# Chunk scores over all 128 rows in a linear-attention layer, and value products by feature with spread reciprocals in a wedge-attention layer

**Profile.** One profiled execution on the slowest core, in us unless ns is written; L12 is line 12 of the kernel. 1 busy time (PEld: TensorE's weight loads), 2 busy tenths in 40 slices (PEclk: granted clock), 3 DMA queues, 4 the chain that ended last, 5 costly groups with the idle time before them and its releaser, 6 DMA issues. The chain is left out here.

```text
span 3310.2 us, 33970 instructions
## 1 busy us (share of the span) xinstructions
PE 2674.6 (81%) x12536; PEld 1656.6 (50%) x12536; DVE 1684.8 (51%) x3451; ACT 1378.1 (42%) x1853; POOL 459.3 (14%) x411
## 2 busy tenths in 40 slices
PE   2888888865888888879994887784688888887998
PEld 1656666542333333355562545453366666665655
DVE  3455555534556665616432778785544444532222
ACT  2333333311555555612223565551366666661121
POOL 0111111110000000000463132232201111000000
PEclk9788888876999999969896989987799989997999
DMA  2000000005333332140246111111200000001000
GB/s 66 7 13 13 13 13 13 7 7 140 54 59 61 63 66 52 27 139 4 52 64 136 52 52 65 39 69 44 57 13 26 26 26 26 13 7 64 13 19 20
DMA packets 126037, 140.94 MB, mean 43 GB/s; under 512 B 38752, under 2 KB 108656, under 8 KB 125872
## 3 DMA queue, kind: packets, MB, share of 16 engines
q1 hardware_dynamic: 113968, 124.07, 13.9%
q0 software_dynamic: 11904, 14.69, 2.7%
HBM read 77.89 MB, written 35.39 MB: 34 GB/s over the span
## 5 line engine op out<-in xcount | busy, mean ns | idle before, releaser
L929 DVE TENSOR_REDUCE xattn_tops<-region 128x2 f32<-128x1024 f32 x256 | 305.6, 1219 | 146.1 <-PE region L735 146.0
L867 ACT ACTIVATE xattn_probs<-region 128x1024 f32<-128x1024 f32 x256 | 256.1, 1022 | 154.1 <-PE region L724 153.3
L2107 PE MATMUL region<-psi_fT 128*128 128x512 f32 x512 | 245.5, 624 | 21.7 <-DVE psi_low L2341 21.1
L122 PE MATMUL region<-gla_xT,weights_even 128*128 128x512 f32 (+1 forms) x416 | 221.0, 687 | 26.7 <-ACT gla_xT L214 26.7
L724 PE MATMUL region<-xattn_qs,xattn_ks 49*128 49x512 f32 x512 | 125.6, 492 | 85.9 <-DVE xattn_tops L929 54.8
L122 PE MATMUL region<-mamba_xT,weights_odd 128*128 128x512 f32 x320 | 169.5, 681 | 5.1 <-DVE mamba_xh L1904 5.1
L2107 PEld LDWEIGHTS region<-psi_fT 128*128 128x128 f32 x512 | 97.1, 200 | 125.4 <-issue 100.6
L122 PEld LDWEIGHTS region<-gla_xT,weights_even 128*128 128x128 f32 (+1 forms) x416 | 82.8, 208 | 151.0 <-issue 119.3
L2128 PE MATMUL region<-psi_ctxv,psi_pT 128*128 128x65 f32 x1024 | 137.4, 300 | 20.8 <-issue 19.4
L2128 PEld LDWEIGHTS region<-psi_ctxv,psi_pT 128*128 128x128 f32 x1024 | 136.3, 216 | 30.0 <-issue 30.0
L751 PE MATMUL region<-xattn_probs,xattn_va 128*32 128x512 f32 x1024 | 144.0, 630 | 1.1 <-ACT xattn_o_T L895 1.1
(11 more groups left out here) (493 smaller groups left out, 5430.4 us busy)
## 6 DMA issues: line engine op xcount, KB each, us to landing
weights_even<-mamba_cs SPq DMA_DIRECT2D x32, 512.0 KB, 4.8
xattn_qs<-xattn_qhi SPq DMA_DIRECT2D x128, 64.0 KB, 2.3
xattn_ks<-xattn_khi SPq DMA_DIRECT2D x128, 64.0 KB, 2.3
moe_sums<-moe_picked SPq DMA_DIRECT2D x9, 512.0 KB, 7.8
gla_x<-in_x SPq DMA_DIRECT2D x8, 512.0 KB, 3.8
x_after_gla<-gla_res SPq DMA_DIRECT2D x8, 512.0 KB, 2.9
xattn_ctxT<-in_ctxT SPq DMA_DIRECT2D x8, 512.0 KB, 4.1
xattn_x<-x_after_gla SPq DMA_DIRECT2D x8, 512.0 KB, 4.1
```

The source lines that it names most:

```text
L122: last = st.nc.tensor.matmul(o[0:m, i, :], w[:, c, col + i * P:col + i * P + m], rhs[:, c, :], start=c == 0, stop=c == kc - 1)
L867: A_(probs[:, p % 3, a, :, :], st.region(f"k{v}")[:], ACT.Exp).then_inc(st.emptying(f"k{v}"), 1)
L929: V.tensor_reduce(tops[:, n % 2, t, a::2], st.region(f"q{u}")[:], AX, ALU.max).then_inc(st.emptying(f"q{u}"), 1)
L2107: last = mm(o[:, a, :], fT[:, h, 0, t * P:t * P + P], fT[:, h, 1 + a, :], start=True, stop=True)
```

**Old kernel.**

| | before |
|---|---|
| median of 3 runs | 3316.36 us (3308.28 to 3322.06) |
| profiled execution, its own time | 3312.32 us |
| its span, first to last instruction | 3310.2 us |
| mean granted TensorE clock | 0.872 |
| TensorE matmul busy | 2674.6 us (81%) |
| weight loads busy | 1656.6 us (50%) |
| VectorE busy | 1684.8 us (51%) |
| ScalarE busy | 1378.1 us (42%) |
| GpSimd busy | 459.3 us (14%) |

**Reference program.**

```python
# first layer: per head, a decayed state over time
h = h * exp(g_t)[..., None] + k_t[..., :, None] * v_t[..., None, :]
o = einsum('bhk,bhkv->bhv', q_t, h)
# the kernel does this in chunks of 128 tokens: causal scores within a chunk,
# with decays taken about the middle of sub-blocks of 32 tokens, and a state between chunks
...
# fifth layer
scores = (geo_w[0] * wedge + geo_w[1] * tensor + geo_w[2] * spinor + geo_w[3] * hodge) / 4.0
w = softmax(scores / temperature, axis=-1)
out = einsum('bhqk,bhkd->bhqd', w, Vh)          # Vh: the context, 512 keys per batch
out = out.transpose(0, 2, 1, 3).reshape(b, sq, d)
return out @ Wo_w.T + Wo_b
```

**Modification.** In the first layer the decayed queries are no longer written in place, but into a tile `qd` that holds both heads of a pair side by side, each in its own row half, with zeros in the other half. So one matmul over all 128 rows gives the scores of two heads (2 x 32 columns) where two matmuls over 64 rows gave 32 columns each. VectorE writes `qd` with two products of 64 rows each; for odd batches `qd` lies in a free part of a weight room. The scores of a chunk now lie in one PSUM bank.

In the fifth layer the values are the stationary operand: a matmul has 64 feature columns of one head as weights and 512 tokens of the transposed exponentials as moving data, so the product comes out by feature, two heads above each other. The softmax sums come from the exponentials' own accumulator; their reciprocals are transposed, spread over 64 rows per head by matmuls with a column of the identity, copied to SBUF (`scale`), and multiplied on the product. The ones column, `attn`, its transposes and their copy are gone; all value products lie in the next batch's score phase, and `out` comes first in the tail.

```diff
             Z["Hs"] = st.sb(f"Hs{s}", [NT - 1, DC, P])
             Z["ats"] = st.sb(f"ats{s}", [2, 2, DC, P])
+            Z["qd"] = st.sb("qd0", [2 * DC * T])[:] if s == 0 else K["rooms"][1][:, 2048:2048 + 2 * DC * T]
+            Z["qd"] = Z["qd"].rearrange("p (a h n) -> p a h n", h=2, n=SUB)
             bufs.append(Z)
         norms = {n: Norm(st, n) for n in ("first", "second", "last")}
...
                     nc.vector.memset(Z["ats"][:], 0.0)
+                    nc.vector.memset(Z["qd"], 0.0)
...
                     elif what == "scores":
                         if i == 0:
                             pe.wait_ge(st.sem("qdec"), b + 1)
-                        o, Eq = st.claim(f"at{b}_{i}"), f3(Z["Eq"], DC)
+                        o = st.claim(f"at{b}_{i}")[:, 0, :].rearrange("p (c h n) -> p c h n", c=DC, h=2)
                         for j in range(NSUB):
-                            for h in range(GH):
-                                r, c, n, to = 64 * (h % 2), h // 2, SUB * (j + 1), i * P + j * SUB
-                                last = mm(o[0:n, h % 2, c * P + j * SUB:c * P + j * SUB + SUB],
-                                          Z["kp"][j][r:r + 64, c * NT + i, :], Eq[r:r + 64, c, to:to + SUB],
-                                          start=True, stop=True)
+                            n = SUB * (j + 1)
+                            for c in range(DC):
+                                last = mm(o[0:n, c, :, j * SUB:j * SUB + SUB], Z["kp"][j][:, c * NT + i, :],
+                                          Z["qd"][:, (c * NT + i) * NSUB + j, :, :], start=True, stop=True)
                         last.then_inc(st.filling(f"at{b}_{i}"), 1)
                     elif what == "o":
                         if i == 0:
...
                         dve.wait_ge(*st.emptied(f"q{b}"))
-                        TT(Z["Eq"], Z["Eq"], flat(Z["q"]), ALU.mult)
+                        if b >= 2:
+                            dve.wait_ge(*st.full(f"at{b - 2}_{NT - 1}"))
+                        Eq, q = f3(Z["Eq"], 8 * NSUB), f3(flat(Z["q"]), 8 * NSUB)
+                        for h in range(2):
+                            rows = slice(64 * h, 64 * h + 64)
+                            TT(Z["qd"][rows, :, h, :], Eq[rows, :, :], q[rows, :, :], ALU.mult)
                         TT(Z["E1"], Z["E1"], flat(Z["q"]), ALU.mult).then_inc(st.sem("qdec"), 1)
...
                         causal = tri[:].bitcast(U32).unsqueeze(1).unsqueeze(1).to_broadcast([P, 2, DC, P])
                         V.copy_predicated(Z["ats"][:, i % 2, :, :, :], causal,
-                                          o[:, :, 0:D].rearrange("p r (c n) -> p r c n", c=DC)).then_inc(
+                                          o[:, 0, :].rearrange("p (c r n) -> p r c n", c=DC, r=2)).then_inc(
                                               st.emptying(f"at{b}_{i}"), 1)
                     elif what == "square":
...
-        ctxvs = [st.sb(f"ctxv{i}", [NT, GH, 65]) for i in range(2)]
+        ctxvs = [st.sb(f"ctxv{i}", [NT, D]) for i in range(2)]
         ctxT, featT = st.sb("ctxT", [DC, T]), st.sb("featT", [DC, T])
-        attn = st.sb("attn", [NT, D])
+        scale, recipT = st.sb("scale", [DC, T]), st.sb("recipT", [P])
         proj, proj_b = st.sb("proj", [DC, 24 * GH]), st.sb("proj_b", [24 * GH])
         gen = st.sb("gen", [G2, 24])
...
                 for i in range(GQ):
                     yield "score", b, i
-                    if i in (1, 2, 5, 6):
-                        yield "turn", b - 1, 4 + 2 * (i // 4) + (i - 1) % 4
-                    if i in (4, 8):
-                        yield "pv", b - 1, 2 + i // 5
+                    if i == 0:
+                        yield "sums", b - 1, 0
+                    if i == 1:
+                        yield "pv", b - 1, 0
+                    if i in (2, 4, 6, 7):
+                        yield "turn", b - 1, (2, 4, 6, 7).index(i) + 4
+                    if i == 3:
+                        yield "spread", b - 1, 0
+                    if i == 10:
+                        yield "pv", b - 1, 1
+                    if i in (9, 12):
+                        yield "scaled", b - 1, i // 12
                     if i in (0, 1, 3, 5, 7, 9, 10):
                         yield "features", b + 1, (0, 1, 3, 5, 7, 9, 10).index(i)
                     if i == 3:
...
                 yield "score", b, GQ
                 yield "growth", b + 2, 0
                 yield "exp", b, 0
-                yield "attnT", b - 1, 0
+                yield "out", b - 1, 0
                 yield "fT", b + 1, 0
                 yield "exp", b, 1
+                yield "residual", b - 1, 0
                 yield "turn", b, 0
                 yield "turn", b, 1
-                yield "out", b - 1, 0
+                yield "norm", b - 1, 0
                 yield "fT", b + 1, 1
                 yield "exp", b, 2
-                yield "norm", b - 1, 0
-                yield "pv", b, 0
                 yield "turn", b, 2
                 yield "turn", b, 3
                 yield "fT", b + 1, 2
                 yield "exp", b, 3
-                yield "pv", b, 1
                 yield "fT", b + 1, 3
                 yield "sin", b + 2, 0
...
                     elif what == "pv":
                         if i == 0:
-                            pe.wait_ge(st.sem(f"ctxv_in{b % 2}"), 16 * NT * (b // 2 + 1))
-                        pe.wait_ge(*st.emptied(f"pT{b}_{i}_0"))
-                        pe.wait_ge(*st.emptied(f"pT{b}_{i}_1"))
+                            pe.wait_ge(st.sem(f"ctxv_in{b % 2}"), 16 * (b // 2 + 1))
+                        for h in (2 * i, 2 * i + 1):
+                            pe.wait_ge(*st.emptied(f"pT{b}_{h}_0"))
+                            pe.wait_ge(*st.emptied(f"pT{b}_{h}_1"))
                         o = st.claim(f"pv{b}_{i}", ring="pv")
-                        for t in range(NT):
-                            for j in range(NT):
-                                last = mm(o[:, 65 * t:65 * t + 65], pTs[i % 2][:, j, t * P:t * P + P],
-                                          ctxvs[b % 2][:, j, i, :], start=j == 0, stop=j == NT - 1)
+                        for j in range(NT):
+                            for r in range(2):
+                                h = 2 * i + r
+                                last = mm(o[64 * r:64 * r + 64, :], ctxvs[b % 2][:, j, 64 * h:64 * h + 64],
+                                          pTs[r][:, j, :], start=j == 0, stop=j == NT - 1)
                         last.then_inc(st.filling(f"pv{b}_{i}"), 1)
-                    elif what == "attnT":
-                        pe.wait_ge(*st.emptied(f"pv{b}_{GH - 1}"))
-                        pe.wait_ge(*st.emptied(f"pv{b}_{GH - 2}"))
-                        transposes(st, pe, f"attnT{b}", attn, ident[:])
+                    elif what == "sums":
+                        pe.wait_ge(st.sem("recip"), b + 1)
+                        tr(st.claim(f"sums{b}")[0:GQ, 0, 0:P], recip[:], ident[:]).then_inc(st.filling(f"sums{b}"), 1)
+                    elif what == "spread":
+                        pe.wait_ge(*st.emptied(f"sums{b}"))
+                        o = st.claim(f"spread{b}")
+                        for c in range(DC):
+                            for t in range(NT):
+                                for r in range(2):
+                                    k = NT * (2 * c + r) + t
+                                    last = mm(o[64 * r:64 * r + 64, c, t * P:t * P + P],
+                                              ident[0:GQ, k:k + 1].to_broadcast([GQ, 64]), recipT[0:GQ, :],
+                                              start=True, stop=True)
+                        last.then_inc(st.filling(f"spread{b}"), 1)
                     elif what == "out":
-                        pe.wait_ge(*st.emptied(f"attnT{b}"))
+                        for c in range(DC):
+                            pe.wait_ge(*st.emptied(f"pv{b}_{c}"))
                         token_major(st, f"out{b}", featT, wo)
...
-                        sp.wait_ge(*st.full(f"pv{b - 2}_{GH - 1}"))
-                    src = tokens(A["ctx"], b)
-                    for t in range(NT):
-                        sp.dma_start(ctxvs[b % 2][:, t, :, 0:64], src[:, t, :].rearrange("p (h d) -> p h d", h=GH)).then_inc(
-                            st.sem(f"ctxv_in{b % 2}"), 16)
+                        sp.wait_ge(*st.full(f"pv{b - 2}_{DC - 1}"))
+                    sp.dma_start(ctxvs[b % 2][:], tokens(A["ctx"], b)).then_inc(st.sem(f"ctxv_in{b % 2}"), 16)
...
                         for k in range(NT * i, NT * i + NT):
                             last = A_(scores[b % 2][:, k, :], scores[b % 2][:, k, :], ACT.Exp, scale=-1.0,
-                                      bias=low[:, b % 2, k:k + 1])
+                                      bias=low[:, b % 2, k:k + 1], accum_out=sums[:, b % 2, k:k + 1])
                         last.then_inc(st.sem("exped"), 1)
```

(46 more changed lines are left out.)

**Estimate beforehand.** In the wedge attention TensorE was taken to bound the score phase, and hand-overs between TensorE and ScalarE the tail. 42 us saved there and 8 us in the first layer gave 3316 - 42 - 8 = 3266 us, range 3230 to 3298.

**Outcome.** Change in run time: -3.2%.

The changed kernel takes 3208.0 us (median of 4 runs, 3205.4 to 3219.1) against 3318.0 us for the kernel before on the same chip (median of 4, 3308.3 to 3322.1): a ratio of 0.9681, with a 95% interval of 0.9657 to 0.9706. That is 110 us less; 50 were forecast, and the lower end of the range was 3230 us.

A forecast was written before the change was run, and what follows sets the result against it.

The forecast's parts named there:

- The wedge attention, work: Fifth layer: value products leave the tail and return as cheaper pairs in the score phase; 5 us saved per batch.
- the sizes of the two phases: Fifth layer, per batch: the score phase grows by 3 us and the tail shrinks by net 8 us.
- The first layer: First layer's scores: 128 instructions become 64 per batch, at 70 to 115 ns each; 1 us per batch, 8 in all.
- The extra product on VectorE: First layer, before the scores: a second VectorE product of 1.2 us delays the chain by some 0.65 us.
- The exponentials' sums: Fifth layer's tail: the sums cost about 1 us, leaving net 8 us of the 9 us saved per tail.
- The strongest way to the other side: Unpaired products add 9 us per batch, PSUM waits eat the tail's gain, first layer loses 1: about 3340 us; slower 0.04.

**Why the prediction was wrong.**

The main cause of the measured 110 us: TensorE's busy time fell, by work taken away in the wedge attention and, in both layers, by a granted clock that stood at 1.2 GHz for less time. The prediction had no term for the clock. In the traces TensorE lost 128 us of busy time in the two layers. By the durations below, about 49 us of that are work taken away in the wedge attention, while the first layer's own work grew by about 6 us; so some 85 us are the clock, by this estimate. 18 us came back as idle time in the first layer.

**The wedge attention, work: right.** The forecast took away value products of 9.1 us in the tail and 7.4 in the score phase, and put back 8 us of products in pairs, 2 us for the spread and 1 us for the exponentials' sums: 5 us saved per batch. At full clock the trace has 14.7 us of products and 1.0 us of transposes of attn gone and 7.3 + 2.0 + 0.3 us put back, 6.1 us per batch or 49 us in eight. The forecast had named the transposes and given them no price. The Trainium skill, page "TensorEngine Tiling (Array Packing)", section "Available Configurations", lists 128 x 64 as two independent tiles; this case's trace agrees, 228 ns per product of 512 columns against 467 ns for a full-width one. That the pairing counts was shown by taking the alternation away: 339 ns each, and a layer 27.7 us longer.

**The wedge attention, the sizes of the two phases: one right, one wrong.** The score phase was to grow by 3 us and grew by 2 (52 to 54 us in the batch compared). The tail was to shrink by 8 us net and shrank by 14 (31 to 17 us). Its shape was right: the products left, the projection moved beside the exponentials, and ScalarE's idle time of 10.9 us before the feature copies went. But the tail had run at a mean clock of 0.79, and runs at 1.00 now. The instructions that stayed, the projection and two groups of transposes, took 15.3 us before and 11.7 after. With the 9.1 us of products, part of them at 1.2 GHz, and the 1.0 us of transposes of attn that makes 13.7 of the 14 us. The 3.6 us of clock are the largest part of the 6 that the forecast lacked.

**The clock: the step that failed.** The prediction read durations from a tail that ran in part at 1.2 GHz, took away those of the products, and left all others at their old price; it had no term for the clock, neither in the sum nor in the range. The time at 1.2 GHz fell from 157 to 75 us in the wedge attention. TensorE's busy time in that layer fell by 82 us, 49 of them work by the durations above, so about 33 us are left for the clock; the whole layer gave 85 where 42 were forecast. That clock was worth time by itself. With nothing changed but the value products widened from 65 to 128 columns, 63 of them useless, the kernel before took 3291.7 us instead of 3314.7, and the time at 1.2 GHz in that layer fell to 110 us.

Why the clock stays up in the changed tail is only in part shown. Over half of the gain from the widening stands at the end of the layer, where the last batch's products follow each other; in the middle of the layer it gave 1 us per batch, and the change 11, of which 6.1 are work. Of the two falls in the tail compared, the first (2659 to 2666 us) came with a wait of 3.2 us for the exponentials, the second (2679 to 2686 us) in a run of 65-column products. The change took away both the narrow products and that wait: TensorE's longest wait in the new tail is 2.1 us. No run separates the two.

**The first layer: direction right by luck, mechanism wrong.** 8 us, 1 us per batch, were booked for half as many score instructions, estimated at 70 to 115 ns each, after 0.65 us for a second product on VectorE. These terms do not give 1 us but a span: 128 instructions at 48 ns are 6.1 us, 64 at 70 to 115 ns are 4.5 to 7.4, so the batch would change between 1.0 us less and 1.9 us more, and the best end was booked. The new ones take 107 ns at full clock against 48 ns for the half-height ones, which overlap: 6.9 us per batch against 6.1. The work grew. What made the layer 27 us shorter is again the clock, about 150 us at 1.2 GHz instead of 249.

Before, it fell in each batch behind the first two chunks' matmuls of 32 columns and stayed down for 13 us of uninterrupted work (in later batches about 20 us, with a pause in them), and again in short stretches behind pauses of TensorE, 14 us in the batch compared. In the changed kernel the long stretch is gone. The short ones are still there, and there is a new one, from 324 to 331 us in the batch shown, with the wait ahead of the state products. With half-height matmuls kept and only widened from 32 to 64 columns, the kernel took 3282.1 us, 33 us less than before, and this layer was 31 us shorter, so neither the full height nor the halved count was needed for a gain. With the full height and 32 columns it took 3400.3 us, 87 us more, with about 359 us at 1.2 GHz; some 27 of the 87 us are the larger work, by an estimate. The number of columns is not the whole account: in one batch of the kernel with the widened half-height matmuls the clock had fallen ahead of the scores and stayed down for 34 us, and that batch took 87.7 us where others took 75.4. In the changed kernel the clock is down at the same place, and comes back within the scores. That its full-height matmuls of 64 columns do this is likely and not shown: no run varies the height alone with the clock down.

**The extra product on VectorE: right.** The forecast saw that the second 64-row product of 1.2 us delays the copy ahead of the state products, and took off 0.65 us per batch. From the start of the output product to the first state product, before and then after:

```profile
320.05 12.31 PE L131 MATMUL region<-weights_even,gla_work 128*128 128x256 f32 x48 [2.06 <-ACT gla_work L481]
...
334.60 0.68 PE L357 MATMUL region<-gla_work 128*128 128x128 f32 x4 [1.36 <-issue]
```

```profile
310.38 10.63 PE L131 MATMUL region<-weights_even,gla_work 128*128 128x256 f32 x48 [2.06 <-ACT gla_work L484]
...
325.62 0.77 PE L361 MATMUL region<-gla_work 128*128 128x128 f32 x2 [3.69 <-issue]
```

That is 14.55 us before and 15.24 after, 0.7 us more. TensorE's waits at this place grew by more than that, with the total time, the times and the longest:

```profile
PE region L357 <- issue: 10.5, 7, 2.4
```

```profile
PE region L361 <- issue: 28.6, 8, 3.7
```

With the waits for VectorE's work on the residual at the same place (2.8 and 0.4 us), they are 13.3 us before and 29.0 after: 15.7 us, or 2 us per batch, most of the 18 us of busy time that the first layer lost again as idle time. The larger part is TensorE itself, which arrives earlier, since its output product takes 10.6 us instead of 12.3 at the better clock. What the forecast did not see is a second price: the clock falls in this wait, as told above. What that costs was not measured by itself. The kernel with wider half-height matmuls, without the second product, waits there for 11.5 + 2.0 us, and its batch takes 75.4 us in most cases, against 78.5 in the changed kernel.

**The exponentials' sums: right.** About 1 us per batch was booked. The 16 accumulator reads show up with 187 ns each, 3.0 us per batch, but they overlap with the exponentials:

```profile
2616.43 0.71 ACT L2248 ACTIVATE weights_even<-weights_even,psi_low 128x512 f32<-128x512 f32 x1
2617.04 0.19 ACT L2248 ACTIVATION_READ_ACCUMULATOR weights_even<-weights_even,psi_low 128x1 f32 x1
2617.13 0.71 ACT L2248 ACTIVATE weights_even<-weights_even,psi_low 128x512 f32<-128x512 f32 x1
```

One starts 0.70 us after the other, where 16 took 10.2 us before, 0.64 each: 1 us per batch, in a tail that ScalarE now bounds (16.5 us busy of 17).

**The strongest way to the other side did not come.** It asked for products that do not pair, and booked 9 us per batch for them (its own numbers give 10: 32 products at 480 ns are 15.4 us against 7.4 before, and 2 for the spread); they pair. Even taken apart they left the kernel at 0.9795 of the time before.

On the clock, the Trainium skill, page "TensorE: Matmul & The Clock Gate", section "What's actually happening", says that the array runs at 1.2 or 2.4 GHz according to how busy it has been. The traces agree on the two levels. The same section puts the price of the ramp under 1% of a typical kernel's span. In this kernel the clock fell again in every batch, and the kernel with the widened score matmuls, which kept it up in most batches of one layer, was 1.1% faster (ratio 0.9888): more than that figure, and the measurement decides.

**What to carry to other kernels.**

Where TensorE bounds a stretch, read the granted clock of that stretch before pricing a change to it: a duration at a mean of 0.8 is not the price of the work, and a change that alters what TensorE streams there can move every other instruction of the stretch as well. Where the clock falls beside a run of matmuls with few moving columns, try whether more columns in the same instructions, even useless ones, hold it: it took a few lines here, and was worth 33 us in one layer and 23 us in the other. Then look at the waits ahead of such a run, batch by batch: where the clock had fallen in a wait and was down when the half-height matmuls began, more columns did not bring it back. Put outputs of 64 rows on alternating halves of the array's columns, neighbour by neighbour in the queue.

**What the runs showed that was not expected.**

- Useless work made the kernel faster, twice, beyond its interval: 3282.1 and 3291.7 us against 3314.7.
- TensorE at 100% busy ran at a granted clock of 0.50 for 13 us (341 to 354 us of the kernel before). A full engine by the busy share is not a fast one; just before it had issued the 64 half-height matmuls of 32 columns of two chunks in 3.07 us, and 32 more came at the start of the stretch.
- The same code took 75.4 us for one batch and 87.7 for another in one execution (first layer, wider half-height matmuls): the clock was at 1.2 GHz when the scores of the slow one began, and stayed there for 34 us.
- Full-height matmuls of 32 columns cost 149 ns each at 1.2 GHz, and half-height ones on alternating row halves 81 ns (5.18 us for 64), 48 ns at full clock. Half-height ones of 64 columns cost 53 ns at full clock (3.38 us for 64), hardly more than those of 32.
- Two products on the same column half, one after the other, still took 339 ns per 512 columns, less than the 467 ns of a full-width one. No run here says why.
